# Experts: the halves of odd experts exchanged between row tiles, and an even and an odd expert gated in one Pool product

## What was changed

The gates are stored with the even experts first, then the odd ones. For odd experts the two halves of the up weights are loaded in exchanged places, so that their gated (linear) product runs on rows 0 to 63 and their plain (SiLU) product on rows 64 to 127. Gate rows are loaded by two transfers in place of one: the odd experts' gates to partitions 0 to 63, the even ones' to 64 to 127, four runs of 1,856 bytes (4 experts x 116 x 4) per partition where one run of 14,848 bytes (4 x 8 x 116 x 4) was. Pool then gates an even and an odd expert in one product of 464 elements on 128 partitions; there are still four products for a group.

```diff
@@ -335,7 +335,7 @@
 
     NE, HID, KF = 8, 170, 128
     KT = HID - KF
-    LOADS = 8
+    LOADS = 10
 
     def __init__(self, nc, stack, landed, dram):
         sb = lambda n, s: stack.enter_context(nc.sbuf_tensor(n, s, F32, side="right"))
@@ -349,7 +349,8 @@
     def load(self, sp):
         KF, HID, dram, landed = self.KF, self.HID, self.dram, self.landed
         for k, w in enumerate(("ffn_w1", "ffn_w3")):
-            sp.dma_start(self.w13[:, :, k], dram[w][:, 0:KF].rearrange("e k c -> k e c")).then_inc(landed, 16)
+            for odd in range(2):
+                sp.dma_start(self.w13[:, odd::2, (k + odd) % 2], dram[w][odd::2, 0:KF].rearrange("e k c -> k e c")).then_inc(landed, 16)
             sp.dma_start(self.w13_tail[:, :, k], dram[w][:, KF:HID].rearrange("e k c -> k e c")).then_inc(landed, 16)
         sp.dma_start(self.w2[:], dram["ffn_w2"][:, :, 0:KF].rearrange("e c k -> c e k")).then_inc(landed, 16)
         sp.dma_start(self.w2_tail[:], dram["ffn_w2"][:, :, KF:HID].rearrange("e c k -> c e k")).then_inc(landed, 16)
@@ -2902,7 +2903,9 @@
             dve.wait_ge(S.sem, S.at(f"both{q}"))
             dve.tensor_tensor(one1[:, at], one1[:, at], pr[:, at], ALU.mult).then_inc(S.mark(f"picked{q}"), 1)
             dve.wait_ge(S.sem, S.at(f"picked{q}"))
-            dve.tensor_tensor(m.gates[:, at], one1[:, at], wide(rs, at), ALU.mult).then_inc(S.mark(f"gates{q}"), 1)
+            odd_last = m.gates[:, at].rearrange("p j (two e) -> p j e two", two=2)
+            dve.tensor_tensor(odd_last, one1[:, at].rearrange("p j (e two) -> p j e two", two=2), rs[:, at].unsqueeze(2).unsqueeze(3).broadcast_to(list(odd_last.shape)),
+                              ALU.mult).then_inc(S.mark(f"gates{q}"), 1)
 
         square_sum(0)
         for g in range(NG + 2):
@@ -2958,9 +2961,9 @@
     wdn, wdn_tail = sb("ex_wdn", [KF, NE, C]), sb("ex_wdn_tail", [NT * KT, NT, C])
     gT = sb("ex_gates_turned", [128, GT5, TM])
     z = [sb(f"ex_z{s}", [2 * C, N]) for s in range(R)]
-    gate_rows = [sb(f"ex_gate_rows{s}", [2 * C, JG, NE, TM]) for s in range(R)]
+    gate_rows = [sb(f"ex_gate_rows{s}", [2 * C, JG, NE // 2, TM]) for s in range(R)]
     gate_tail = [sb(f"ex_gate_tail{s}", [NT * KT, NT, JG, TM]) for s in range(R)]
-    gz = [sb(f"ex_gz{s}", [2 * C, NE, N]) for s in range(R)]
+    gz = [sb(f"ex_gz{s}", [2 * C, NE // 2, N]) for s in range(R)]
     silu = [sb(f"ex_silu{k}", [KF, N]) for k in range(3)]
     gated = [sb(f"ex_gated{k}", [NT * KT, N]) for k in range(3)]
     hid = [sb(f"ex_hid{k}", [KF, N]) for k in range(3)]
@@ -2972,7 +2975,7 @@
     S1 = lambda n, steps: Steps(nc, m.whole, n, steps)
     gates_stored = m.whole.enter_context(nc.semaphore("ex_gates_stored"))
     zl = [Landed(nc, m.whole, f"ex_z_landed{s}", 2) for s in range(R)]
-    gl = [Landed(nc, m.whole, f"ex_gates_landed{s}", 1) for s in range(R)]
+    gl = [Landed(nc, m.whole, f"ex_gates_landed{s}", 2) for s in range(R)]
     tl = [Landed(nc, m.whole, f"ex_tails_landed{s}", NE) for s in range(R)]
     stored = [Landed(nc, m.whole, f"ex_stored{s}", 2) for s in range(R)]
     pe_w = S1("ex_pe_w", ["gates", "up0", "up1", "up_tail", "down", "down_tail"])
@@ -2987,6 +2990,10 @@
     pool_g = S1("ex_pool_gated", [f"g{s}{k}" for s in range(R) for k in range(NE // 2)])
     pool_o = S1("ex_pool_out", [f"o{s}" for s in range(R)])
 
+    def linear(e):
+
+        return slice(0, C) if e % 2 else slice(C, 2 * C)
+
     def wrapped(n, i):
 
         return (n, i) if n < NU else (n - NU, i + 1)
@@ -3025,13 +3032,14 @@
             for k in range(2):
                 sp.dma_start(z[s][C * k:C * k + C], m.dram["zt_d"][:, bass.ds(i * R * N + s * N, N)]).then_inc(zl[s].sem, 16)
             rows = m.dram["gates_d"][bass.ds(i * R * JG * NE + s * JG * NE, JG * NE)]
-            sp.dma_start(gate_rows[s][C:2 * C].rearrange("c j e p -> c (j e p)"),
-                         rows.rearrange("(o r) p -> o (r p)", o=1).broadcast_to([C, JG * NE * TM])).then_inc(gl[s].sem, 16)
+            for odd in range(2):
+                one = rows.rearrange("(o j two e) p -> o two j (e p)", o=1, e=NE // 2, two=2)[:, odd]
+                sp.dma_start(gate_rows[s][linear(odd)].rearrange("c j e p -> c j (e p)"), one.broadcast_to([C, JG, NE // 2 * TM])).then_inc(gl[s].sem, 16)
             sp.wait_ge(dve_h.sem, dve_h.before(f"h{s * NBK + UNITS.index('t2')}", i))
             sp.sem_inc(m.gate, 1)
             for t in range(NT):
                 for r, e in enumerate(TAILS[t]):
-                    one = rows.rearrange("(o j e) p -> o e j p", o=1, e=NE)[:, e]
+                    one = rows.rearrange("(o j e) p -> o e j p", o=1, e=NE)[:, NE // 2 * (e % 2) + e // 2]
                     sp.dma_start(gate_tail[s][KT * r:KT * r + KT, t], one.broadcast_to([KT, JG, TM])).then_inc(tl[s].sem, 16)
 
         def store(s, i, ready):
@@ -3092,11 +3100,13 @@
             pe.sem_inc(m.gate, 1)
             b, k = 2 * (n % 3), rows_of(n)
             if e is not None:
-                w, x = wup[:, e, :], gz[s][C:2 * C, e, :]
+                w, gated_rows, plain_rows = wup[:, e, :], linear(e), linear(e + 1)
+                x = gz[s][gated_rows, e // 2, :]
             else:
-                w, x = wup_tail[:, NT * t:NT * t + len(TAILS[t])].rearrange("c e k -> c (e k)"), z[s][C:2 * C]
-            pe.matmul(ps[0:k, b, 0:N], w[0:C], z[s][0:C], start=True, stop=True)
-            pe.matmul(ps[0:k, b + 1, 0:N], w[C:2 * C], x, start=True, stop=True).then_inc(pe_u.mark(f"up{n}"), 1)
+                w, gated_rows, plain_rows = wup_tail[:, NT * t:NT * t + len(TAILS[t])].rearrange("c e k -> c (e k)"), linear(0), linear(1)
+                x = z[s][gated_rows]
+            pe.matmul(ps[0:k, b, 0:N], w[plain_rows], z[s][plain_rows], start=True, stop=True)
+            pe.matmul(ps[0:k, b + 1, 0:N], w[gated_rows], x, start=True, stop=True).then_inc(pe_u.mark(f"up{n}"), 1)
 
         def down(n, i):
             s, e, t = block(n)
@@ -3231,11 +3241,9 @@
             pool.wait_ge(gl[s].sem, gl[s].at(i))
             pool.wait_ge(pe_u.sem, pe_u.before(f"up{s * NBK + NBK - 1}", i))
             pool.sem_inc(m.gate, 1)
-            low = slice(C, 2 * C)
             for k in range(NE // 2):
-                pool.tensor_tensor(gz[s][low, 2 * k:2 * k + 2].rearrange("c e (j p) -> c e j p", j=JG),
-                                   z[s][low].rearrange("c (j p) -> c j p", j=JG).unsqueeze(1).broadcast_to([C, 2, JG, TM]),
-                                   gate_rows[s][low, :, 2 * k:2 * k + 2].rearrange("c j e p -> c e j p"), ALU.mult).then_inc(pool_g.mark(f"g{s}{k}"), 1)
+                pool.tensor_tensor(gz[s][:, k].rearrange("c (j p) -> c j p", j=JG), z[s][:].rearrange("c (j p) -> c j p", j=JG),
+                                   gate_rows[s][:, :, k], ALU.mult).then_inc(pool_g.mark(f"g{s}{k}"), 1)
             pool.wait_ge(pool_g.sem, pool_g.at(f"g{s}{NE // 2 - 1}", i))
             pool.sem_inc(m.gate, 1)
 
```

## The program it belongs to

```python
flat = _rmsnorm(x, ln2_w).reshape(-1, Cx)             # 9280 tokens x 64
probs = softmax(flat @ router_w.T)                    # 8 experts
tp, ti = top_k(probs, 2)
tp = tp / (sum(tp) + 1e-9)
weights = sum(tp[..., None] * one_hot(ti, 8), axis=1) # two gates per token are not zero
for e in range(8):
    hh = silu(flat @ w1[e].T) * (flat @ w3[e].T)      # 170 hidden channels
    out = out + weights[:, e:e+1] * (hh @ w2[e].T)
return x + out
```

## Baseline

| | before |
|---|---|
| median of 3 runs | 1749.22 us (1749.07 to 1755.15) |
| the profiled execution | 1756.03 us, its span 1753.9 us |
| experts phase, first up product to the end | from 1427.83 us of the span |
| PE busy in 1500 to 1550 us | 48.33 us, granted clock 1.00 |
| DVE, ACT, POOL busy in 1500 to 1550 us | 34.13, 20.85, 30.00 us |
| share of the DMA engines in 1500 to 1550 us | 0.59 |
| gate rows of a group | one load of 928.0 KB, median 7.0 us to landing |

### Its profile

How to read it: one execution, slowest core, us unless ns; L and a number is a source line. 1 busy time by engine, 2 the same in 40 slices (tenths; PEclk the granted TensorE clock), 3 DMA queues, 4 the chain that set the end, 5 groups by cost and what they waited for, 6 DMA issues and landing times.

```text
span 1753.9 us, 42438 instructions
## 1 busy us (share of the span) xinstructions
PE 1579.0 (90%) x13520; PEld 1115.8 (64%) x13520; DVE 1192.0 (68%) x2529; ACT 858.0 (49%) x1931; POOL 345.4 (20%) x236
## 2 busy tenths in 40 slices
PE   7988889769958999999999799699998859999998
PEld 4656656635524888888888655588886723444443
DVE  6954555565644577777777556699997646667665
ACT  3333453316525577777777444355554524444443
POOL 1030000000100000000000000245454048566552
PEclk9967787769978799999999899699997569999999
DMA  9912000000054422222222366100000176655560
GB/s 181 166 40 100 1 2 1 1 7 1 15 118 93 85 61 67 66 66 67 60 67 67 100 213 209 36 22 22 22 23 15 41 135 130 132 115 114 123 132 9
DMA packets 187543, 128.30 MB, mean 73 GB/s; under 512 B 88248, under 2 KB 173353, under 8 KB 185961
## 3 DMA queue, kind: packets, MB, share of 16 engines
q1 hardware_dynamic: 187464, 127.27, 31.5%
HBM read 93.39 MB, written 33.56 MB: 72 GB/s over the span
## 4 chain that ended last, share of the span: by engine, by line
PE 65%; DVE 20%; issue 5%; ACT 4%; DMA 3%; SPq 2%; DVEq 0%; ACTq 0%; POOL 0%; POOLq 0%
PE banks L1931 9%; PE banks L3098 9%; PE banks L1900 6%; PE banks L3111 5%; PE banks L1912 4%; PE banks L2130 3%; PE banks L745 3%; PE banks L384 2%; PE banks L1926 2%; DVE ca_sc L2636 2%; DVE ex_hid L3213 2%; DVE ca_rows L2647 2%; PE banks L1882 2%; DVE ca_mx L2631 2%; PE banks L2767 2%
## 5 line engine op out<-in xcount | busy, mean ns | idle before, releaser
L3170 ACT ACTIVATE ex_silu<-banks 128x464 f32<-128x464 f32 (+2 forms) x220 | 122.5, 557 | 185.2 <-PE banks L3099 181.1
L3236 POOL TENSOR_TENSOR ex_gz<-ex_z,ex_gate_rows 64x928 f32<-64x928 f32 x80 | 180.1, 2281 | 101.1 <-DMA ex_gate_rows<-gates_d 100.6
L2024 DVE TENSOR_REDUCE jo_max<-banks 116x4 f32<-116x580 f32 x160 | 121.9, 762 | 81.8 <-PE banks L1900 81.8
L2697 POOL TENSOR_TENSOR ca_k<-ca_t 128x290 f32<-128x290 f32 x32 | 25.7, 805 | 737.0 <-DVE ca_t L2623 737.0
L1931 PE MATMUL banks<-jo_v,jo_pt 128*116 128x65 f32 x1280 | 166.8, 274 | 0.0
L3098 PE MATMUL banks<-ex_z,ex_wup 64*128 64x464 f32 x320 | 151.2, 573 | 10.9 <-issue 10.9
L1931 PEld LDWEIGHTS banks<-jo_v,jo_pt 128*116 128x116 f32 x1280 | 145.0, 184 | 21.7 <-issue 1.0
L3099 PE MATMUL banks<-ex_gz,ex_wup 64*128 64x464 f32 x320 | 151.2, 573 | 0.0
L3206 DVE TENSOR_TENSOR ex_hid<-banks,ex_silu 128x464 f32<-128x464 f32 x160 | 100.2, 635 | 65.1 <-ACT ex_silu L3170 63.6
L2028 DVE TENSOR_TENSOR jo_sc<-banks,jo_max 116x580 f32<-116x580 f32 x160 | 121.9, 762 | 10.9
L1900 PE MATMUL banks<-jo_x,jo_q 64*116 64x145 f32 x1280 | 124.5, 314 | 1.0 <-ACT jo_q L1971 1.0
(11 more groups left out here) (456 smaller groups left out, 3547.0 us busy)
## 6 DMA issues: line engine op xcount, KB each, us to landing
po_cx<-ctx_d SPq DMA_DIRECT2D x64, 290.0 KB, 3.9
ex_gate_rows<-gates_d SPq DMA_DIRECT2D x20, 928.0 KB, 7.0
ctx_d<-jo_ctx SPq DMA_DIRECT2D x64, 280.0 KB
img<-in_x SPq DMA_DIRECT2D x96, 128.0 KB, 6.4
ex_gate_tail<-gates_d SPq DMA_DIRECT2D x160, 76.1 KB
jo_x<-xt_d SPq DMA_DIRECT2D x128, 36.2 KB, 2.0
ca_z<-zt_d SPq DMA_DIRECT2D x64, 72.5 KB, 2.2
ex_z<-zt_d SPq DMA_DIRECT2D x40, 116.0 KB, 2.6
```

Source lines behind the costliest of these rows:

```text
L2024: dve.tensor_reduce(mx[u][:].rearrange("p (j r) -> p j r", r=2), scored, X, ALU.max).then_inc(dve_sc.mark(f"max{n}"), 1)
L3170: act.activation(silu[n % 3][0:k], ps[0:k, 2 * (n % 3), 0:N], ACT.Silu).then_inc(act_s.mark(f"s{n}"), 1)
L3236: pool.tensor_tensor(gz[s][low, 2 * k:2 * k + 2].rearrange("c e (j p) -> c e j p", j=JG), z[s][low].rearrange("c (j p) -> c j p", j=JG).un ...
```

## Measured

Run time went down by 0.57%.

The change makes the kernel faster by about 0.6%: 1741.53 us against 1751.92 us (medians of 20 runs each), a ratio of 0.9943 with a 95% interval of 0.9924 to 0.9962. Single runs of one kernel lie up to 20 us apart, so the experts phase is compared inside the profiles, one execution of each kernel. What is compared is its steady part, from the first turn of a group's output (its transpose on TensorE) to the last.

The account below looks back on a forecast made before the run. TensorE was taken as the experts stage's limit, so Pool's time counts only where TensorE waits. 1749.2 - 9 (shorter held tails) + 1 (row-tile swaps) = about 1741 us, between 1736 and 1749.

Parts of the forecast that it names:

- 8 us net: Whole kernel: 1749.2 us less 9 (gain counted as 8 to 10 us) plus 1 gives about 1741 us.
- Pool's own saved time is not on the path: Experts stage: Pool's 180 us become some 90, which count only where Pool makes TensorE wait.
- The price of the held tails: VectorE's gating of tail units: 7.1 us of TensorE waits plus 16 x 0.22 us, some 10.6 us.
- The forecast called these down products cold: Down products held back by a slow tail run cold on TensorE, 1.16 instead of 0.94 us.
- tails of up to 1.8 us: VectorE's tails after the change: 0.64 + 1.1, about 1.8 us, which TensorE's own work just about hides.
- A tail is held for at most one Pool product: VectorE's tail gating: assumed to wait for one Pool product at most, 1.1 us after the change.
- Pool is busy under fewer tails: Experts stage: Pool works beside fewer tails after the change; part of the 8 to 10 us gain, no separate size.
- The second gate load, with its shorter rows: Stage's first gate product: ends 1.1 us sooner, which the second, shorter-rowed gate load takes back.
- Exchanged row tiles: TensorE, consecutive experts beginning on the row tile last finished: some 160 swaps of 0.01 us, 1.6 us at most.
- The way to the slower side: Swapped order breaks row-tile overlap: about 80 changes at 0.2 us or more, 16 us, about 1757 us; slower by over 0.5%: 0.09.
- A Pool product of 464 elements takes about 1.1 us: Pool's gate products: cost goes by elements per partition, so 2.28 us for 928 becomes about 1.1 for 464.

## Review

### Why the prediction was right, and what in it was off

The forecast was 1741 us, with faster by over 0.5% and within 0.5% about equally likely; measured were 1741.53 us and a ratio of 0.9943 (0.9924 to 0.9962), an interval that reaches to both sides of that border. That the time came out within 1 us is luck: the forecast started from a median of three runs, 1749.22 us, where 20 runs have 1751.92, and took off 8 us net where 10.4 were measured, and the two errors cancel.

The main cause: VectorE multiplies the gates into the tail units with two inputs from SBUF, and while a Pool instruction is under way such a product does not get done; it ends 0.5 us after that instruction. Before the change Pool's products took 2.2 us, in most groups one had hardly begun when the second tail came, and a tail took up to 2.63 us, more than the 1.75 us or so that TensorE's own work hides. After it, Pool's products take 1.2 us, the longest tail 1.56 us, and TensorE's waits for tails fall from 7.1 us in 16 cases to 0.4 us in one; the steady part of the experts phase (first to last turn of a group's output) goes from 301.6 to 291.2 us, both at a granted clock of 1.00. With the old layout and nothing but each Pool product cut in two, it took 291.2 us too, though Pool worked 197.1 us in all instead of 180.1.

- **Pool's own saved time is not on the path: right.** Its 82.6 us less brought 10.4.
- **The price of the held tails, 7.1 us of waits and 16 times 0.22 us of down products that take longer after a wait (1.16 in place of 0.94 us), 10.6 us: right in its sum.** Measured 10.4 us, with one wait left. The forecast called these down products cold; TensorE's granted clock was 1.00 there, so it is not the clock that makes them longer. From group to group the cost can be followed: a tail of 2.28 us lengthened its group's period (from turn to turn) by about 0.5 us over the undisturbed 15.31, one of 2.03 us by 0.3, and one of 1.56 us by nothing. So TensorE hides a tail of about 1.75 us, an estimate from these three. The forecast expected tails of up to 1.8 us to be just about hidden.
- **A tail is held for at most one Pool product: right**, as the ends of tails and products show, and shorter products alone were enough for the gain. That Pool is busy under fewer tails was counted as a help beside it. It was not needed: the run with the products cut in two has more Pool time and the same gain.
- **What the forecast lacked is the place in a Pool product at which the tail begins.** Before, that place was bad by chance: in most groups the second tail began 0.06 to 0.66 us into a product of 2.2 us and had to wait for nearly all of it. With the change's layout and loads but Pool still on 64 partitions with products of 2.2 us, Pool began some 1.4 us later and the steady part was 292.7 us. With the change's layout and two of its products joined to one of 2.2 us, Pool began as late, and it was 292.0 us. With nothing but a useless Pool product of 1.2 us ahead of the others in the kernel before, it was 292.7 us as well, though the timed runs of that kernel leave its gain anywhere from 0.4 to 8.1 us. So either the shorter products or the later start gives most of the 10.4 us, and they do not add. The change has both, and how much each did in it cannot be told apart; the run with the products cut in two, where Pool began only some 0.5 us later than before, shows that short ones do not need the late start.
- **The second gate load, with its shorter rows, was counted only at the first gate product of the phase: too little.** It comes in every group: the second of the two loads landed 5.2 us after the previous group's turn (median) where the one load had landed at 3.8, and Pool starts some 0.3 us after the landing. That is the later start, a second way to the gain that the forecast did not have. In the opening, the first up product came 8.63 us after the tokens had landed, and 7.77 before; with the same two loads and the old order of row tiles it was 7.92, so the load took back about as much as forecast, or more.
- **Exchanged row tiles cost up to 1.6 us: too high.** The undisturbed period of a group is 15.31 us in the old and in the new order, and with the row tiles put back in order the steady part is 291.1 instead of 291.2 us. The 0.01 us between two starts does not pile up. The way to the slower side, an overlap broken at some 80 changes for 16 us, did not occur.
- **A Pool product of 464 elements takes about 1.1 us: a little low.** Undisturbed it took 1.17, mean 1.25 us with the tails' turn between. The saved total was 82.6 us where 90 were counted.

That 10.4 us of gain in one pair of profiles met 10.39 us of median difference is partly luck too, as the difference of the medians is known to some 3 us.

The Trainium skill's page "GPSIMD Engine Reference", section "Specifications", has GpSimd's SBUF interfaces shared with VectorE, with contention for VectorE instructions in a 2-port mode or with two SBUF inputs. This case's traces agree: the tail product with two SBUF inputs took 0.64 to 2.63 us before the change, while VectorE's product ahead of it, which reads one input from PSUM, took 0.62 to 0.64 us throughout the same stretch.

### What to carry to other kernels

Where VectorE reads two inputs from SBUF while Pool works, look at the length of a single Pool instruction, not only at Pool's total: cut into pieces shorter than what the waiting engine can hide, the same Pool work cost nothing here. Before a gain is put down to less work, try the kernel before with the same work cut up or started later; here an added, useless instruction of 1.2 us took 8.9 us off the steady part in its profiled execution, where the change took 10.4. A gain that hangs on such a start is not safe: with Pool's long products started later still, in the change's layout, the steady part went back up from 292.7 to 294.4 us in the profiles.

### What the runs showed of the hardware that was not expected

- The wait goes both ways: the Pool product behind a held tail took 2.55 in place of 2.17 us.
- Pool's product of 464 elements took the same on 64 partitions (median 1.17 us) and on 128 (1.18 us).
- Two products on the two row halves of TensorE ran side by side in either order, and changing the order from unit to unit cost nothing (steady parts of 291.1 and 291.2 us).
- The opening of the phase varies with TensorE's clock. After a stretch in which TensorE stood idle the granted clock was 0.50, the lower level (1.2 GHz), as from 1420 to 1425 us before the change, where it computed nothing. Of the 5 us from 1430 it was 0.90 on average before, 0.55 after, although the first products began within 0.5 us of each other; this took back about 0.8 us up to the first turn and has no cause in the change that the runs show.

```profile
1430.00:1435.00 5.00, 5.00 (x28) 1.94 (x24) 2.57 (x4) 2.57 (x5) 4.38 (x3) 0.90 0.95 172
```

```profile
1430.00:1435.00 5.00, 5.00 (x18) 1.98 (x16) 1.93 (x3) 1.67 (x3) 1.47 (x2) 0.55 1.01 188
```

These are the two stretches, before and then after; the third number from the end is the granted clock.
